# Queries of the second attention as pairs of 64-column matmuls

**Profile.** The page is one execution under the profiler, slowest core; times in us unless marked ns, Lnnn a source line. Parts: engine busy times, 40 slices in busy tenths (PEclk is TensorE's granted clock), DMA queues, the critical chain, the costliest instruction groups (busy, mean ns, idle before and its releaser), DMA issues.

```text
span 470.5 us, 9222 instructions
## 1 busy us (share of the span) xinstructions
PE 412.7 (88%) x3196; PEld 291.3 (62%) x3196; DVE 353.8 (75%) x858; ACT 273.7 (58%) x683; POOL 157.4 (33%) x282
## 2 busy tenths in 40 slices
PE   5779888228999989999999999999999989789974
PEld 2467767125566653666677777767777757566743
DVE  2999997405777753799888788889888865558775
ACT  3456542113777751056966677677666674557882
POOL 3996563240000005555444334444443330110100
PEclk9999989758999999999999999999999989999998
DMA  7984185991011101630000000000000000000001
GB/s 203 315 228 142 50 308 195 367 309 47 24 47 47 35 24 56 194 120 1 1 1 3 1 0 1 2 1 1 1 2 1 1 1 2 1 0 2 22 31 38
DMA packets 32653, 33.27 MB, mean 71 GB/s; under 512 B 10592, under 2 KB 27488, under 8 KB 32352
## 3 DMA queue, kind: packets, MB, share of 16 engines
q1 hardware_dynamic: 31840, 30.59, 20.5%
q0 software_dynamic: 768, 2.10, 1.4%
HBM read 27.96 MB, written 4.72 MB: 69 GB/s over the span
## 4 chain that ended last, share of the span: by engine, by line
PE 75%; DVE 10%; ACT 6%; DMA 5%; issue 2%; POOL 1%; SPq 0%; ACTq 0%; DVEq 0%; POOLq 0%
PE psum L1342 17%; PE psum L1273 8%; PE psum L1354 6%; PE psum L1418 6%; PE psum L1365 6%; PE psum L1394 6%; PE psum L1380 4%; DMA big<-in_L_ffn_down_w_dram 4%; PE psum L1275 3%; PE psum L1123 3%; PE psum L1488 2%; PE psum L1109 2%; DVE big L953 2%; PE psum L1499 1%; PE psum L1310 1%
## 5 line engine op out<-in xcount | busy, mean ns | idle before, releaser
L1342 PE MATMUL psum<-lnT,a_all 128*128 128x256 f32 x384 | 91.1, 387 | 1.0 <-ACT lnT L608 0.7
L1342 PEld LDWEIGHTS psum<-lnT,a_all 128*128 128x128 f32 x384 | 70.4, 190 | 21.1 <-issue 11.1
L953 DVE TENSOR_TENSOR big<-psum,rope_sb 128x768 f32<-128x768 f32 x64 | 58.2, 951 | 24.4 <-PE psum L1342 24.4
L417 POOL TENSOR_TENSOR big<-big 64x512 f32<-64x512 f32 x31 | 39.2, 1265 | 104.7 <-DVE big L953 104.7
L625 ACT ACTIVATE ln_sb<-psum,nmax 128x256 f32<-128x256 f32 x128 | 60.3, 483 | 17.9 <-DVE nmax L961 17.9
L970 DVE TENSOR_SCALAR ln_sb<-ln_sb,rsum 128x256 f32<-128x256 f32 x128 | 64.0, 560 | 1.1
L637 ACT COPY big<-psum 128x512 f32<-128x512 f32 x64 | 34.4, 589 | 42.8 <-PE psum L1380 42.8
L961 DVE TENSOR_REDUCE nmax<-psum 128x2 f32<-128x512 f32 x64 | 41.0, 682 | 7.3 <-PE psum L1365 7.3
L418 POOL TENSOR_TENSOR big<-big 64x512 f32<-64x512 f32 x31 | 39.9, 1288 | 1.8
L547 ACT COPY ln<-big 128x1024 f32 x21 | 21.9, 1047 | 27.4 <-DMA big<-in_L_ffn_down_w_dram 16.4
L1273 PE MATMUL psum<-wst,lnT 128*32 128x512 f32 x120 | 36.1, 593 | 0.6 <-DVE wst L863 0.2
(11 more groups left out here) (215 smaller groups left out, 913.7 us busy)
## 6 DMA issues: line engine op xcount, KB each, us to landing
big<-in_L_ffn_gate_w_dram SPq DMA_DIRECT2D x1, 4096.0 KB, 15.8
big<-in_L_ffn_up_w_dram SPq DMA_DIRECT2D x1, 4096.0 KB, 15.5
big<-in_L_ffn_down_w_dram SPq DMA_DIRECT2D x2, 2048.0 KB, 17.6
big<-in_L_xattn_Wq_dram SPq DMA_DIRECT2D x1, 2048.0 KB, 11.9
big<-in_L_xattn_Wo_dram SPq DMA_DIRECT2D x1, 2048.0 KB, 11.3
big<-in_L_xattn_w_kc_q_dram SPq DMA_DIRECT2D x1, 1536.0 KB, 16.7
moe_in<-zero SPq DMA_DIRECT2D x1, 1280.0 KB, 6.3
ln_sb<-moe_in SPq DMA_DIRECT2D x10, 128.0 KB, 2.2
```

The costliest lines, as they stand in the source:

```text
L953: ins = dve.tensor_tensor(prod[:, s % 2, at, :], q, rope_sb[:, k], ALU.mult)
L1342: mm = pe.matmul(ps[bank + j // 2][:, (j % 2) * N:(j % 2 + 1) * N], a_all[:, p, c, at:at + P], lnT[:, c, b * N:(b + 1) * N], start=(c == 0 ...
```

**Old kernel.**

- time, median of 3 runs: 472.69 us (472.38 to 473.42)
- profiled execution, its own time: 472.38 us
- its span in the trace: 470.5 us
- TensorE matmul busy: 412.7 us (88%)
- TensorE weight load busy: 291.3 us (62%)
- VectorE busy: 353.8 us (75%)
- ScalarE busy: 273.7 us (58%)
- mean granted TensorE clock: 0.967
- share of the query matmuls, L1342, in the chain that ended last: 17%

**Task.**

```python
q_hk = (hidden_q @ Wq.T).reshape(Bv, Sv, H, K)            # 16 heads, K = 128
q_big = jnp.einsum('bshk,hkq->bshq', q_hk, w_kc_q)        # 192 wide per head
q_big = _apply_rope(q_big, sin_q, cos_q)
kv_r = _apply_rope(kv_c, sin_k[None], cos_k[None])
q_r = jnp.einsum('bshq,hqr->bhsr', q_big, W_qr)           # 64 wide
k_r = jnp.einsum('bld,hdr->bhlr', kv_r, W_kr)
scores = jnp.einsum('bhsr,bhlr->bhsl', q_r, k_r)
attn = jax.nn.softmax(scores, axis=-1)
ctx_c = jnp.einsum('bhsl,bld->bhsd', attn, kv_r)
ctx_lat = jnp.einsum('bhsd,hkd->bhsk', ctx_c, w_kc_kv)
...
return ctx @ Wo.T
```

**Change tried.** Each matmul of the queries, which computed 128 columns of the weights at once, becomes two matmuls of 64 columns. The first writes partitions 0 to 63 of the same PSUM region, the second partitions 64 to 127. Both read the same moving data. `LO` and `HI` are these halves.

```diff
                 for j, at in enumerate((P, 0, 2 * P)):
                     for c in range(C):
-                        mm = pe.matmul(ps[bank + j // 2][:, (j % 2) * N:(j % 2 + 1) * N], a_all[:, p, c, at:at + P],
-                                       lnT[:, c, b * N:(b + 1) * N], start=(c == 0), stop=(c == C - 1))
+                        for g, rows in enumerate((LO, HI)):
+                            mm = pe.matmul(ps[bank + j // 2][rows, (j % 2) * N:(j % 2 + 1) * N],
+                                           a_all[:, p, c, at + g * P // 2:at + (g + 1) * P // 2],
+                                           lnT[:, c, b * N:(b + 1) * N], start=(c == 0), stop=(c == C - 1))
                 mm.then_inc(S["qbig_ps"], 1)
```

**Predicted.** TensorE was taken to bound the second attention's steps of about 6.3 us. Saving 0.13 us a step over 32 steps, 4.2 us, gave 468.5 us, between 465.8 and 472.8.

**Outcome.** The edit saved 0.84% of the run time.

| | before | after |
|---|---|---|
| time, median of 5 runs | 472.69 us | 468.81 us (467.79 to 469.72) |
| ratio to before, 95% interval | | 0.9916 (0.9892 to 0.994) |
| profiled execution, its own time / its span | 472.38 / 470.5 us | 468.81 / 467.1 us |
| TensorE matmul busy | 412.7 us | 408.9 us |
| TensorE weight load busy | 291.3 us | 276.0 us |

The kernel became faster by 3.9 us. A second comparison of the same two kernels, told with the experiments, gave 0.9897 (0.9865 to 0.993).

A forecast was written before the change was run, and what follows sets the result against it.

The forecast's parts named there:

- The rate does not change with the width: Queries of the second attention: 24 half-width records replace 12 full-width per step at unchanged arithmetic rate, pairs about 0.215 us.
- What a change of shape costs: From contexts to queries: first query 0.09 us late, 0.1 us more among the queries; up to 0.2 us, counted 0.13.
- How many steps count: Second attention: the saving of 0.13 us a step was counted over 32 steps.
- The sum: Second attention: 0.13 x 32 = 4.2 us saved, nearly all on the path that sets the end.
- The way to the other side: Queries: issue and loading of 24 pairs fall behind, 0.24 us a pair, 2.9 us more, 475.6 us; slower had chance 0.15.

The follow-up runs named there:

- quarters: Against the changed kernel, all queries as four tiles of 32 columns side by side; 471.69 us, ratio to the kernel before 1.0009 (0.9988 to 1.0031).

**Why the prediction was right, and which of its terms were off.**

The main cause of the measured gain: contexts and queries now have the same tile shape, so that TensorE no longer loses time between them once per step. Before, each step had a change from tiles of 128x64 to the full array there. It cost 0.20 us, and without it the step went from 6.23 to 6.03 us where TensorE sets its pace. Halving only two of the three groups of the queries, so that the change of shape moved into the queries, gave back the whole gain: 6.23 us a step, ratio to before 0.9993 (0.9966 to 1.0021). The same matmuls with the full-width group first, and so one change of shape more than before, took 6.38 us a step and 476.53 us against 470.84.

The Trainium skill, "TensorEngine Tiling (Array Packing)", section "Key Properties", says that a change of the tiling mode drains TensorE. The traces agree in so far as no weight load runs ahead across a change: the next load starts only with its matmul there, after the loader (the part of TensorE that loads weights) idled 0.33 to 0.41 us, where from small queries to contexts, of one shape, it starts 0.2 us ahead. That the array has run empty by then is not shown: before the change the last context record ends at 302.13 us, 0.07 us after the first load of the queries began, but the ends of matmuls are modelled in the trace.

Point by point:

- **The rate does not change with the width.** Right. 24 half-width records, 12 pairs side by side, span 2.76 us; less 0.38 us for the last that is 2.38 us over 11 intervals, 0.216 us a pair. The prediction had taken 0.215 us from the contexts. The 12 full-width records before span 2.86 us; less 0.38 us, and less the 0.10 us by which the first was longer than the others, they also come to 0.216 us each. The gain was not a faster stream: the median record is 379 ns in both kernels.
- **What a change of shape costs.** The prediction found up to 0.2 us in the rows (0.09 us late, and 0.1 us too much among the queries), and 0.20 us is what was measured in 22 of the 30 intervals from one row of queries to the next. It then counted only 0.13 us on average, since pairs might lose a little each and VectorE might leave less slack in some steps. Pairs lost nothing. The other reason held in a few intervals, as the next point tells.
- **How many steps count.** The prediction multiplied its average by all 32 steps. Only 22 intervals gave 0.20 us; the other eight together gave 0.4 us. The first two gave 0.13 and 0.19 us. In three early ones, around 200 to 220 us, TensorE waits for VectorE: the three together took 19.41 us before and 19.44 us after. Three others have full-width work right behind the queries, the transposes of the next tokens or one small sum. There the change of shape was only moved from before the queries to behind them, which the prediction did not foresee, and these intervals went from 6.51 to 6.50, from 6.67 to 6.62 and from 6.66 to 6.61 us.
- **The sum.** 4.2 us were forecast, 0.13 x 32. The stage gave 4.8 us (188.38 us from first to last query group before, 183.59 after), about 0.20 x 22 + 0.4. That is 0.15 us on average over 32 steps, where 0.13 us had been counted. The term is a little small, because its discount was a guess, in part for a loss of the pairs that did not come; that it also covered the three intervals with full-width work behind the queries is luck. So is the nearness of the times, 468.5 us forecast and 468.81 measured: the whole kernel gained 3.9 us in this comparison and 1.03% in another, which would be 4.9 us.
- **The way to the other side,** a pair at 0.24 us because issue does not keep up, did not come. The 0.96 us of four context pairs that it was read from were four intervals of 0.216 us and 0.10 us of the change of shape behind them, so it counted the cost that the change removes as one of pairs.

Of the stage's 4.8 us the first traced execution shows 3.4 in its span. 0.25 us went before the first query group, which began that much later (188.65 against 188.40 us) in code that did not change; in four more traces of kernels with the same code there it began between 186.2 and 189.1 us. 1.1 us went behind the last one. In that part TensorE waits 2.03 us for VectorE in both kernels. After the wait the granted clock stayed at 1.00 before; after the change it was at 0.50, the 1.2 GHz level, from 450.2 to 453.3 us, and back at 1.00, the 2.4 GHz level, from 454.0 us. The same 26 records before, with the clock at 1.00, and after, at 0.72 on average (the columns are window, length, busy us and records of TensorE, its loads, VectorE, ScalarE, GpSimd, then clock, DMA share, GB/s):

```profile
453.50:459.50 6.00, 3.67 (x26) 2.06 (x26) 4.65 (x12) 4.86 (x8) 0.00 (x0) 1.00 0.14 45
```

```profile
449.00:455.00 6.00, 4.64 (x26) 2.60 (x26) 3.95 (x10) 4.14 (x7) 0.00 (x0) 0.72 0.14 45
```

When the changed kernel was run again, the same window showed:

```profile
449.00:455.00 6.00, 3.67 (x26) 2.06 (x26) 4.62 (x11) 4.85 (x8) 0.00 (x0) 1.00 0.15 48
```

with 3.67 us for the same records, and the ratio of that comparison was 0.9897 (0.9865 to 0.993). From its last query group to the end it took 93.9 us then, against 94.9 in the first trace and 93.7 before. So the 1.1 us do not come from the change, but vary from one execution to another. The intervals of both comparisons overlap; where in them the gain lies is not settled closer than about 3 to 6 us.

**What to carry to other kernels.**

Where TensorE sets the pace and its matmuls have different tile shapes, list the order of shapes in a step and count the changes: a load that starts together with its matmul, after an idle loader, marks each. Splitting a full-width matmul into halves side by side cost nothing in rate here, and pays only if it joins a neighbour of that shape; if the other neighbour is full width, the change of shape is only moved. And a loss read from rows is better counted at its full size, with the discount taken on the number of steps in which the engine is really the bound and in which the change of shape goes and is not only moved.

**What the runs showed of the hardware.**

The cost of a change of shape has two parts. The first matmul starts about 0.10 us late, whatever the width that follows (0.96 or 0.97 us from contexts to queries with full width or quarters, 0.86 without a change). Then this first matmul is longer, by what goes with its own weight load. In the stream a matmul record lasts 379 ns; the first after a change to full width lasts 483 ns with a load of 190 ns, to halves 430 ns with a load of 133 to 137 ns, and to quarters 404 ns with a load of 110 ns. Each time the first is longer by its load less about 85 ns, which fits a first load that is in part not hidden. The 430 ns were measured in two places: behind the full-width group when that group stood first, and in the small queries, which follow the scores. Late start and longer first matmul of a change to halves make 0.10 + 0.05 us, the 0.15 us by which the step with one change more was longer. That these are the two parts is read from three widths and was not tested apart.

With the shape kept, weight loads run ahead of running matmuls that use the same 128 rows, 0.21 us early in the kernel after. With quarters, 48 matmul records and as many loads went through in 2.8 us, 58 ns each, and 128 columns of weights still took about 0.22 us, as with halves or full width.
